# Gate logits from f16 halves turned one slot later, in place of an fp32 turn and an fp32 product

**Profiler page.** One profiled execution on the slowest core, in us unless ns is written; L12 is line 12 of the kernel. 1 busy time (PEld: TensorE's weight loads), 2 busy tenths in 40 slices (PEclk: granted clock), 3 DMA queues, 4 the chain that ended last, 5 costly groups with the idle time before them and its releaser, 6 DMA issues. The chain is left out here.

```text
span 1034.2 us, 46773 instructions
## 1 busy us (share of the span) xinstructions
PE 967.4 (94%) x13512; PEld 798.5 (77%) x13512; DVE 871.9 (84%) x3910; ACT 834.6 (81%) x2520; POOL 731.0 (71%) x1156
## 2 busy tenths in 40 slices
PE   5999999999999999999999999973699999999995
PEld 4788899888988888888888898862366766766664
DVE  5999999999999999999999999984865565666553
ACT  5889999999999999999999999971577667576561
POOL 7677777777777777777777777762177777677673
PEclk9999999999999999999999999995799999999998
DMA  3999888989899888999898988991222322221212
GB/s 112 163 164 174 169 170 171 174 168 175 164 173 174 169 170 168 173 172 174 165 174 169 174 169 168 174 162 36 52 45 48 58 69 51 61 71 31 62 41 72
DMA packets 457484, 135.15 MB, mean 131 GB/s; under 512 B 434400, under 2 KB 450784, under 8 KB 457440
## 3 DMA queue, kind: packets, MB, share of 16 engines
q1 hardware_dynamic: 456576, 132.44, 66.9%
q10 hardware_dynamic: 864, 2.16, 0.6%
HBM read 16.58 MB, written 4.19 MB: 20 GB/s over the span
## 5 line engine op out<-in xcount | busy, mean ns | idle before, releaser
L451 ACT ACTIVATE probs<-neg,negmax 128x120 f32<-128x120 f32 x1024 | 320.4, 387 | 47.5 <-DVE negmax L480 47.1
L480 DVE CUSTOM_DVE_ANT_0 neg<-bk_s,bias_sb 128x120 f32<-128x120 f32 x1024 | 226.3, 275 | 5.2 <-PE bk_s L605 2.3
L299 POOL CAST parts<-probs 128x480 f16<-128x480 f32 x256 | 150.8, 589 | 96.1 <-ACT probs L451 96.1
L1194 POOL TENSOR_TENSOR hid<-hid_f,hid 128x512 f16<-128x512 f32 x128 | 166.8, 1308 | 65.4 <-ACT hid L1148 64.8
L307 POOL TENSOR_TENSOR parts<-o_sb,parts 128x256 f16<-128x256 f32 x256 | 171.7, 671 | 51.1 <-ACT parts L416 49.2
L605 PE MATMUL bk_s<-qk 64*128 64x120 f32 x2048 | 181.4, 295 | 6.4 <-issue 4.0
L557 DVE TENSOR_TENSOR parts<-probs,parts 128x480 f16<-128x480 f32 x256 | 171.9, 672 | 0.0
L1250 DVE TENSOR_TENSOR hid_f<-bk_u,silu 128x512 f32<-128x512 f32 x128 | 88.4, 691 | 84.5 <-POOL hid L1194 39.7
L605 PEld LDWEIGHTS bk_s<-qk 64*128 64x128 f32 x2048 | 135.1, 186 | 28.5 <-issue 8.4
L408 ACT COPY qk<-bk_a 128x496 f32<-128x496 f32 x256 | 146.4, 572 | 2.5 <-PE bk_a L592 2.4
L648 PE MATMUL bk_o<-v_hi,w_f 120*128 120x65 f16 x1024 | 121.1, 196 | 1.5 <-DMA w_f<-parts 1.5
(11 more groups left out here) (167 smaller groups left out, 3445.9 us busy)
## 6 DMA issues: line engine op xcount, KB each, us to landing
y_all<-y SPq DMA_DIRECT2D x128, 64.0 KB, 2.0
wst<-ffn_w SPq DMA_DIRECT2D x64, 96.0 KB, 2.5
w_f<-parts SPq DMA_TRANSPOSE x260, 3.7
x_sb<-x SPq DMA_DIRECT2D x64, 64.0 KB, 2.3
out<-x_sb SPq DMA_DIRECT2D x16, 256.0 KB, 2.2
ctx_f<-ctx_t SPq DMA_DIRECT2D x64, 60.0 KB, 2.4
w_f<-wqkv_t ACTq DMA_DIRECT2D x3, 512.0 KB, 5.1
wp_sb<-wp_t ACTq DMA_DIRECT2D x1, 512.0 KB, 6.2
```

Of the source, the lines that this page charges most:

```text
L299: pool.tensor_copy(p_parts[g][:, 0, :, 0:K], probs[g % 2][:, :, :]).then_inc(p_hi_ready, 1)
L451: e = nc.scalar.activation(probs[g % 2][:, i, :], neg[g % 2][:, i, :], ACT.Exp, bias=negmax[g % 2][:, i:i + 1], scale=-1.0)
L480: r = nc.vector.tensor_tensor_reduce(out=neg[g % 2][:, i, :], in0=bk_s[i % 2][:, (i // 2) * K:(i // 2 + 1) * K], in1=bias_sb[:, :], scale= ...
L1194: nc.gpsimd.tensor_tensor(hid[1][par][:, ic, :], hid_f[ic % 2][:, :], hid[0][par][:, ic, :], ALU.subtract).then_inc(hid_lo_ready, 1)
```

**Starting point.**

| what | value |
|---|---|
| median of 3 runs | 1038.46 us (1037.01 to 1039.77) |
| profiled execution | 1036.01 us, span 1034.2 us |
| attention in full flow (200 to 680 us) | PE 475.68, DVE 478.20, ACT 450.89, POOL 362.75 us busy of 480 |
| last slots, 680 to 705 us | PE 17.59 us busy of 25 |
| gate product, from 200 to 680 us | 90 fp32 passes, median 256 ns each |
| fp32 turn of the second normalisation | median 283 ns |
| f16 turns of the first | median 219 ns each |
| ScalarE copies: `x2T`, `xT`, logits | median 275, 372, 191 ns |
| last batch: fp32 turn starts / `xg_lo` subtraction | 706.59 us / 706.77 us, 0.43 us long |

**Reference program.**

```python
# attention: 16 heads of 64
x = x + _L0_xattn_ref(_layernorm(x), ctx, ctx, bias, Wq, Wk, Wv, Wp)
# experts: 8, each takes its 32 best tokens of a batch
x = x + _L0_ffn_ref(_layernorm(x), gate_w, w_gate, w_up, w_down)

def _L0_ffn_ref(x, gate_w, w_gate, w_up, w_down):
    ...
    logits = jnp.einsum('bsd,ed->bse', x, gate_w)
    affinity = jax.nn.softmax(logits, axis=-1)
    affinity = jnp.transpose(affinity, (0, 2, 1))
    gating, idx = jax.lax.top_k(affinity, k)
    x_in = x[bidx, idx]
    h = silu(einsum('bekd,eid->beki', x_in, w_gate)) * einsum('bekd,eid->beki', x_in, w_up)
    x_e = jnp.einsum('beki,edi->bekd', h, w_down)
    return jnp.zeros_like(x).at[bidx, idx].add(gating[..., None] * x_e)
```

**Modification.** The gate weights are scaled by 256 and split once into f16 halves. The fp32 turn of `xn2` is replaced by two f16 turns of `xg_hi` and `xg_lo`, one slot later and at the end of the first group; the fp32 gate product by three f16 products at the end of the second group. ScalarE copies 256 f16 elements in the place of 128 fp32 ones and undoes the scale when it copies the logits. The attention has one more slot at its end, and the written-out slots in front are seven and not five.

```diff
-FRONT = 5
-DRAIN = 4
+GSCALE = 256.0
+FRONT = 7
+DRAIN = 5
...
-        x2T = sb("x2T", [D, S], F32)
+        x2T = sb("x2T", [D, 2, S], F16)
+        gate_hi, gate_lo = sb("gate_hi", [D, E], F16), sb("gate_lo", [D, E], F16)
...
# GpSimd, the slot's statistics
+                if not live(t + 1) and not live(t - 4):
+                    return
...
# ScalarE
+                    nc.scalar.activation(gate_hi[:, :], gate_sb[:, :], ACT.Copy, scale=GSCALE).then_inc(gate_hi_ready, 1)
...
-                    if live(tw - 4):
-                        if some(tw - 4):
-                            act.wait_ge(logits_written, tw - 4)
-                        nc.scalar.copy(x2T[:, :], x2_turned).then_inc(x2T_ready, 1)
-                if gw == GROUPS - 1 and live(tw - 4):
-                    act.wait_ge(logits_written, tw - 3)
-                    nc.scalar.copy(logits[:, tw - 4, :], gate_out).then_inc(logits_ready, 1)
+                if gw == 0 and live(tw - 5):
+                    act.wait_ge(x2T_written, tw - 4)
+                    if some(tw - 5):
+                        act.wait_ge(logits_written, tw - 5)
+                    nc.scalar.copy(x2T[:, :, :].rearrange("p a b -> p (a b)"), x2_turned).then_inc(x2T_ready, 1)
+                if gw == 2 and live(tw - 5):
+                    act.wait_ge(logits_written, tw - 4)
+                    nc.scalar.activation(logits[:, tw - 5, :], gate_out, ACT.Copy, scale=1.0 / GSCALE).then_inc(logits_ready, 1)
...
# VectorE
-                    if some(t - 4):
-                        dve.wait_ge(x2T_written, t - 4)
...
+                    nc.vector.scalar_tensor_tensor(out=gate_lo[:, :], in0=gate_sb[:, :], scalar=GSCALE,
+                                                   in1=gate_hi[:, :], op0=ALU.mult, op1=ALU.subtract).then_inc(gate_ready, 1)
...
# TensorE
                 if g == 2:
...
-                    if live(t - 4):
-                        if some(t - 4):
-                            pe.wait_ge(x2T_ready, t - 4)
-                        pe.wait_ge(xn2_ready, t - 3)
-                        nc.tensor.transpose(x2_turned, xn2[:, :], ident[:, :]).then_inc(x2T_written, 1)
...
-                if g == GROUPS - 1 and live(t - 4):
-                    pe.wait_ge(x2T_ready, t - 3)
-                    if live(t + 1):
-                        pe.wait_ge(xT_ready, t + 2)
-                    nc.tensor.matmul(gate_out, x2T[:, :], gate_sb[:, :],
-                                     start=True, stop=True).then_inc(logits_written, 1)
+                if g == 0 and live(t - 5):
+                    pe.wait_ge(xg_ready, t - 4)
+                    if live(t):
+                        pe.wait_ge(xT_ready, t + 1)
+                    if some(t - 5):
+                        pe.wait_ge(logits_ready, t - 5)
+                    nc.tensor.transpose(x2_turned[:, 0:S], xg_hi[:, t - 5, :], ident_h[:, :])
+                    nc.tensor.transpose(x2_turned[:, S:2 * S], xg_lo[:, t - 5, :], ident_h[:, :]).then_inc(x2T_written, 1)
+                if g == 1 and live(t - 5):
+                    if isinstance(t, int) and t == 5:
+                        pe.wait_ge(gate_ready, 1)
+                    pe.wait_ge(x2T_ready, t - 4)
+                    nc.tensor.matmul(gate_out, x2T[:, 0, :], gate_hi[:, :], start=True, stop=False)
+                    nc.tensor.matmul(gate_out, x2T[:, 0, :], gate_lo[:, :], start=False, stop=False)
+                    nc.tensor.matmul(gate_out, x2T[:, 1, :], gate_hi[:, :],
+                                     start=False, stop=True).then_inc(logits_written, 1)
```

More of the change, by code:

```diff
@@ L137, in attention @@
         bk_a, bk_o, bk_y, bk_m = (bank(n) for n in ("bk_a", "bk_o", "bk_y", "bk_m"))
-        xn_turned, x2_turned, gate_out = bk_m[:, 0:128].bitcast(F16), bk_m[:, 128:256], bk_m[:, 256:256 + E]
+        xn_turned, x2_turned, gate_out = bk_m[:, 0:128].bitcast(F16), bk_m[:, 128:256].bitcast(F16), bk_m[:, 256:256 + E]
         loaded_wv, loaded_wq, loaded_wk = sem("loaded_wv"), sem("loaded_wq"), sem("loaded_wk")
@@ L167, in attention @@
         proj_written, x1_ready = sem("proj_written"), sem("x1_ready")
+        gate_hi_ready, gate_ready = sem("gate_hi_ready"), sem("gate_ready")
         logits_written, logits_ready = sem("logits_written"), sem("logits_ready")
@@ L417, in step @@
                 if gw == 2:
-                    if live(tw - 4):
-                        act.wait_ge(x2T_written, tw - 3)
                     if live(tw + 1):
@@ L484, in step @@
                     r.then_inc(neg_ready, 1)
-                if g == 0:
+                if g == 0 and (live(t + 1) or live(t - 4)):
                     if live(t + 1):
@@ L562, in step @@
                                                    in1=wp_hi[:, :, :], op0=ALU.mult, op1=ALU.subtract).then_inc(wp_ready, 1)
+                    dve.wait_ge(gate_hi_ready, 1)
+                    nc.vector.scalar_tensor_tensor(out=gate_lo[:, :], in0=gate_sb[:, :], scalar=GSCALE,
+                                                   in1=gate_hi[:, :], op0=ALU.mult, op1=ALU.subtract).then_inc(gate_ready, 1)
             def slot(t, par):
@@ L667, in step @@
                 if g == 2:
-                    if some(upto(t - 4)):
-                        pe.wait_ge(logits_ready, upto(t - 4))
                     if live(t) and some(t + 1):
                         pe.wait_ge(xT_ready, t + 1)
-                    if live(t - 4):
-                        if some(t - 4):
-                            pe.wait_ge(x2T_ready, t - 4)
-                        pe.wait_ge(xn2_ready, t - 3)
-                        nc.tensor.transpose(x2_turned, xn2[:, :], ident[:, :]).then_inc(x2T_written, 1)
                     if live(t + 1):
+                        if some(upto(t - 5)):
+                            pe.wait_ge(logits_ready, upto(t - 5))
                         pe.wait_ge(xn_parts_ready, t + 2)
```

**Estimate beforehand.** TensorE was taken as the pace: 0.14 us a slot saved over 64 slots, or 9 us, less 1 us kept by VectorE and about 1 us at the last batch, gave 1031.5 us, range 1027.5 to 1037.

**After the run.** Change in run time: +0.74%.

The changed kernel takes 1046.49 us (median of 5 runs, 1043.95 to 1047.56) against 1038.20 us for the kernel before: a ratio of 1.0074, interval 1.0055 to 1.0092. It is slower by about 8 us.

The account below looks back on a forecast made before the run.

Parts of the forecast that it names:

- TensorE as the pace: Middle of the attention stage: TensorE runs without gaps, waits for nothing recurring in every slot, and sets the pace.
- VectorE was taken for the next limit: VectorE's score reductions start about 0.2 us after score products end in two of four groups: about 0.2 us a slot to give.
- TensorE's saving: Gate product: three f16 products replace two fp32 passes costing 0.29 us, saving 0.11 to 0.17 us a slot, 0.14 taken.
- the turns: Two f16 turns at 0.06 us each replace one fp32 turn at 0.12, moving nothing except to another group.
- VectorE's lack of slack: VectorE's records cover 478.20 of 480 us; this was to keep 1 us of the 9 us gain.
- ScalarE's longer copy: Copy of the turned tile grows from 0.27 to about 0.37 us in another group; ScalarE's waits on VectorE absorb it.
- The drain: Last batch: its turn waits for both halves, and one more copy and slot follow, about 1 us once.
- The strongest way to the other side: VectorE already paces, 0.14 us becomes waits, ScalarE delays exponentials, the drain shows alone: 1040 us; slower by over 0.3% 0.06.

**Why the prediction was wrong.**

**The outcome.** Forecast were 1031.5 us, faster; measured were 1046.49 us against 1038.20, slower by 0.74%. The main cause of the loss is SyncE, the engine that issues the DMAs. The change writes out two more slots in front of every engine's loop. In SyncE's program that moves the loop by 54 instructions, and at its new place each pass has 0.29 us more of fixed gaps (0.135 us behind the branch, 0.17 us some 40 instructions on, a little less elsewhere). Over the 27 passes of its loop that makes 7.8 us, and SyncE has too little slack to hide them. With SyncE's loop alone put back to start at slot 5, the changed kernel took 1036.49 us beside 1036.49 for the kernel before; with 54 already met waits ahead of that loop, which bring it to the slower place again, it took 1045.92 beside 1037.28, some 3 us of it from the waits themselves.

**TensorE as the pace: right for the kernel before, but it did not run without gaps.** The forecast took TensorE to set the pace and to run without gaps in the middle of the attention stage. With SyncE's loads of the context left out from the third batch on, the kernel before still took 1035.97 us (ratio 0.9995), so SyncE was not its limit. TensorE's four groups add up to 10.37 us there, and the slot was 10.53. The forecast read a slot without the loop's branch; without the context loads, where TensorE waits for no transpose, the branch adds 0.34 us to a pass of two slots, and 10.37 + 0.17 is the measured slot of 10.54.

**This step failed: VectorE was taken for the next limit, with about 0.2 us a slot to give, and SyncE had no term at all.** Neither its nearly full queue nor the cost of two more written-out slots was in the sum. In the kernel before, SyncE waited only 7.1 us of 480 for its data, or 0.16 us a slot, and not all of that could be had. Even with its loop at the old place the change gains nothing measurable (ratio 1.0008): the slot falls from 10.53 to 10.50 us, while TensorE waits 15.0 us from 200 to 680 us for transposes, before 5.9. Without the context loads, which gives SyncE room, the changed kernel took 1028.84 us and the kernel before 1035.97. So about 7 us were there to be had, and in the full kernel they turn into waits for the transposes.

**Whether those 7 us are the gate product's is open.** Besides the cheaper products, 0.25 us a slot, the 0.17 us at TensorE's branch are gone in the changed kernel without the context loads. With seven written-out slots as the only change, the kernel before loses that gap too (4.5 us of waits become 0.2), though TensorE waits elsewhere there. By this sum either saving alone would bring TensorE's slot, to 10.29 or 10.37 us, below the 10.42 at which it stopped; no run has one without the other and with room for SyncE.

**The size of TensorE's saving was put too low.** Forecast were 0.11 to 0.17 us a slot from the gate product, three f16 products at 0.04 to 0.06 us each. Measured, they add 0.06 us to their group together, for the old product's 0.30; the turns cost what was forecast (0.11 us for two f16 ones, 0.12 for the fp32 one). The sum of TensorE's four groups fell from 10.37 to 10.12 us.

**VectorE's lack of slack was there, one limit later.** When SyncE had room, VectorE was busy for 479.61 of 480 us, and the slot stopped at 10.42 us, not at 10.12. From 10.54 that is 0.12 us a slot, where the forecast gave VectorE about 0.2.

**ScalarE's longer copy cost nothing that can be measured.** The copy of the turned tile grew from 0.275 to 0.372 us as forecast, and the exponentials of the group it moved to start about 0.5 us later (4.94 us behind the slot's first scores, not 4.45). Both stayed when SyncE's loop alone was put back, and that kernel was level with the one before.

**The drain is half of what was forecast.** The last batch was expected to end about 1 us later, for its later turn and one more slot. From the start of the last group of scores to the last copy of logits it took 22.56 us, before 22.08: 0.5 us more.

**The strongest way to the other side named the wrong engine and the wrong size.** It was said to be VectorE's pace with the drain on top, 1040 us. What happened was a pace of SyncE's, which the diff's larger number of written-out slots had slowed.

**What to carry to other kernels.**

Where several engines run within a few per cent of each other, count the engine that issues the DMAs among them. Its wait time per slot (here 0.16 us) is about the most that a saving elsewhere can bring as long as its own work stays, and it may bring less (here 0.03). The busy shares of a profile's page do not show it, as they leave out the issuing of DMAs. A change of how many slots are written out moves the loops of all engines in their programs; give each engine its own number, so that one that has no need of the change keeps its code, and compare the fixed gaps of its loop in the two traces. When a wait for a DMA grows and the queue itself waits for nothing, look at the queue's instructions, not at the data.

**What the hardware showed that was not expected.**

The same 94 instructions of SyncE's loop take 0.29 us longer a pass when they stand 54 instructions later: 0.234 us behind the branch and not 0.099, and 0.17 us more in front of the 39th to 42nd instruction. The traces put that second place at a fixed point of the program. Counted from the first instruction of SyncE that the trace records, the largest of these gaps (0.143 us) stands in front of the 208th in the changed kernel, in the kernel before with seven written-out slots, and in the run with the 54 waits. In the changed kernel without context loads, whose loop has other instructions and starts elsewhere, a gap of 0.139 us stands in front of the 208th too; the same instruction has 0.045 in the kernel before without these loads, where it stands elsewhere. In the faster placement the 204th and 205th, the 91st and 92nd of the loop, have a far smaller excess (0.03 us together). The gaps have nearly the same length in all passes (the largest 0.141 to 0.147 us), and no instruction packets went with them: the two queues for instructions carried 26 and 24 packets in the whole run, before 23 and 21, where SyncE's loop makes 27 and 28 passes.

The Trainium skill, "Runtime: NRT & Kernel Launch", section "Instruction fetch mechanics", says that an engine takes in its instructions in blocks of 256 and that passing into a new block is mostly hidden. Here something at a fixed place was not hidden, 0.17 us in each pass; that this place is such a border no run here shows.

A SyncE transpose issue takes 1.43 us and a load 0.6, so 7.6 us of a 10.66 us slot are issuing, and the rest is mostly waits already met and register work, 0.02 to 0.06 us each with 0.03 to 0.06 in front of most of them. The Trainium skill, "DMA: Bandwidth & Descriptors", section "Issuing engines are not separate DMA queues", says that issuing from several engines saves only the issuing engine's own time, usually small beside the transfer. In this trace a transpose lands 3.8 us after its issue starts, so the issue is over a third of that and not small, and SyncE's issuing set the pace.

ScalarE's, GpSimd's and TensorE's loops moved as well. Behind its branch GpSimd's gap fell from 0.21 to 0.11 us and ScalarE's grew from 0.10 to 0.18, and TensorE's gap of some 0.3 us a pass is gone. What these do to the time was not tried apart.
